# Top-k selection by radix search: bits as two whole numbers, counts shared by VectorE and ScalarE

## What was changed

The selection takes the bit pattern of each probability apart into two whole numbers, held as fp32: the upper 16 bits (`high`), searched for 7 rounds, and then the distance of `high` from what those rounds found times 65536 plus the lower 16 bits (`value`), searched for 8. In each round VectorE counts by compares the whole of one candidate and half of the elements of the second; ScalarE counts the third candidate and the other half of the second by sums of `Sign(bound - value)`, with bounds that lie between whole numbers. TensorE makes the three totals by three matmuls into one accumulation: a constant, VectorE's counts, and minus one half times ScalarE's sums. VectorE then counts how many totals reach 1024 and writes all six bounds of the next round with one instruction. The constants of the rounds change, two PSUM banks are used in turn, and three small tiles of the mixer become one.

```diff
-PAIRS_OF_BITS, HIGH_PAIRS = 15, 7
+HIGH_ROUNDS, LOW_ROUNDS = 7, 8
+ROUNDS = HIGH_ROUNDS + LOW_ROUNDS
+LOW_ONE = 65536.0
+BOUNDS = 6
...
-        q = N.sb("q", [P, B * P])
+        q, high, low, value = (N.sb(n, [P, B * P]) for n in ("q", "high", "low", "value"))
+        high_i, low_i = (N.sb(n, [P, B * P], I32) for n in ("high_i", "low_i"))
         mask = N.sb("mask", [P, B * P])
...
-        high = N.sb("high", [P, B * P], BF16)
-        reach = N.sb("reach", [P, 3, B * P])
-        reach_high = N.sb("reach_high", [P, 3, B * P], BF16)
-        cand = N.sb("cand", [P, 4], I32)
-        mix = N.sb("mix", [P, 4], I32)
-        got = N.sb("got", [P, 3], I32)
+        reach, signs = (N.sb(n, [P, B * P + B * P // 2]) for n in ("reach", "signs"))
+        bound, tried = (N.sb(n, [P, BOUNDS]) for n in ("bound", "tried"))
+        passed = N.sb("passed", [P, 3])
+        found = N.sb("found", [P, 1])
+        shift = N.sb("shift", [P, 1])
         cnt = N.sb("cnt", [P, 3])
+        cnt_v, cnt_s = (N.sb(n, [P, 3]) for n in ("cnt_v", "cnt_s"))
         lim = N.sb("lim", [P, 3])
...
+        HALF = B * P // 2
+        level = lambda n: n + 1 if n < HIGH_ROUNDS else n - HIGH_ROUNDS
+        offsets = lambda n: c["offsets"][:, BOUNDS * level(n):BOUNDS * (level(n) + 1)]
...
+                dve.memset(cnt_v[:], 0.0).then_inc(cnt_zeroed, 1)
+                dve.memset(cnt_s[:], 0.0).then_inc(cnt_zeroed, 1)
+                dve.wait_ge(cnt_zeroed, START + 2)
...
                 chain.link(dve, dve.tensor_copy(q[:], psQ[:]))
-                dve.tensor_copy(high[:], q[:].bitcast(BF16)[:, 1:2 * B * P:2]).then_inc(split_done, 1)
-                chain.link(dve, dve.tensor_copy(cand[:], c["pair_i"][:, 0:4]))
-                dve.wait_ge(split_done, START + 1)
-                for pair in range(PAIRS_OF_BITS):
-                    src, out = (high, reach_high) if pair < HIGH_PAIRS else (q, reach)
-                    for n in range(3):
-                        last = dve.tensor_scalar(out[:, n], src[:], cand[:, n:n + 1].bitcast(F32), None, ALU.is_ge, ALU.add,
-                                                 accum_out=cnt[:, n:n + 1])
-                    last.then_inc(cnt_ready, 1)
-                    dve.wait_ge(tot_ready, START + pair + 1)
-                    chain.link(dve, dve.scalar_tensor_tensor(got[:], tot[0][:, 0:3], float(CAP), c["pair_f"][:, 3 * pair:3 * pair + 3],
-                                                             ALU.is_ge, ALU.mult))
-                    chain.link(dve, dve.scalar_tensor_tensor(mix[:], c["pair_i"][:, 4 * pair + 4:4 * pair + 8], got[:, 0:1],
-                                                             cand[:, 3:4].to_broadcast([P, 4]), ALU.bitwise_xor, ALU.bitwise_xor))
-                    chain.link(dve, dve.scalar_tensor_tensor(cand[:], mix[:], got[:, 1:2], got[:, 2:3].to_broadcast([P, 4]),
-                                                             ALU.bitwise_xor, ALU.bitwise_xor))
-                kth = cand[:, 3:4].bitcast(F32)
-                dve.tensor_scalar(mask[:], q[:], kth, None, ALU.is_gt, ALU.add, accum_out=cnt[:, 0:1]).then_inc(gt_ready, 1)
-                chain.link(dve, dve.tensor_scalar(eq[:], q[:], kth, None, ALU.is_equal))
+                chain.link(dve, dve.tensor_scalar(high_i[:], q[:].bitcast(I32), 16, None, ALU.arith_shift_right))
+                dve.tensor_copy(high[:], high_i[:]).then_inc(value_ready, 1)
+                dve.tensor_copy(bound[:], offsets(0)).then_inc(bound_ready, 1)
+                dve.wait_ge(value_ready, START + 1)
+                for n in range(ROUNDS):
+                    src = high if n < HIGH_ROUNDS else value
+                    dve.wait_ge(bound_ready, START + n + 1)
+                    dve.tensor_scalar(reach[:, 0:2 * HALF], src[:], bound[:, 0:1], None, ALU.is_ge, ALU.add, accum_out=cnt_v[:, 0:1])
+                    dve.tensor_scalar(reach[:, 2 * HALF:3 * HALF], src[:, 0:HALF], bound[:, 1:2], None, ALU.is_ge, ALU.add,
+                                      accum_out=cnt_v[:, 1:2]).then_inc(cnt_ready, 1)
+                    if n == 0:
+                        chain.link(dve, dve.tensor_scalar(low_i[:], q[:].bitcast(I32), 65535, None, ALU.bitwise_and))
+                    if n == 1:
+                        chain.link(dve, dve.tensor_copy(low[:], low_i[:]))
+                    if n + 1 < ROUNDS and n + 1 != HIGH_ROUNDS:
+                        chain.link(dve, dve.tensor_scalar(tried[:], offsets(n + 1),
+                                                          bound[:, 5:6], None, ALU.add))
+                    dve.wait_ge(tot_ready, START + n + 1)
+                    chain.link(dve, dve.tensor_scalar(passed[:], tot[n % 2][:, 0:3], float(CAP), None, ALU.is_ge, ALU.add,
+                                                      accum_out=found[:]))
+                    steps = c["steps"][:, level(n):level(n) + 1].to_broadcast([P, BOUNDS])
+                    if n + 1 == HIGH_ROUNDS:
+                        chain.link(dve, dve.scalar_tensor_tensor(shift[:], steps[:, 0:1], found[:, 0:1], bound[:, 5:6], ALU.mult, ALU.add))
+                        chain.link(dve, dve.tensor_scalar(value[:], high[:], shift[:], LOW_ONE, ALU.subtract, ALU.mult))
+                        chain.link(dve, dve.tensor_tensor(value[:], value[:], low[:], ALU.add))
+                        dve.tensor_copy(bound[:], offsets(n + 1)).then_inc(bound_ready, 1)
+                    elif n + 1 < ROUNDS:
+                        dve.scalar_tensor_tensor(bound[:], steps, found[:, 0:1], tried[:], ALU.mult, ALU.add).then_inc(bound_ready, 1)
+                    else:
+                        chain.link(dve, dve.scalar_tensor_tensor(shift[:], steps[:, 0:1], found[:, 0:1], bound[:, 5:6], ALU.mult, ALU.add))
+                kth = shift[:]
+                dve.tensor_scalar(mask[:], value[:], kth, None, ALU.is_gt, ALU.add, accum_out=cnt[:, 0:1]).then_inc(gt_ready, 1)
+                chain.link(dve, dve.tensor_scalar(eq[:], value[:], kth, None, ALU.is_equal))
                 dve.tensor_tensor_scan(rank[:], c["one"].to_broadcast([P, B * P]), eq[:], 0.0, ALU.mult, ALU.add).then_inc(eq_ranked, 1)
                 dve.wait_ge(gt_counted, START + 1)
-                chain.link(dve, dve.tensor_scalar(lim[:, 0:1], tot[1][:, 0:1], -1.0, float(CAP), ALU.mult, ALU.add))
+                chain.link(dve, dve.tensor_scalar(lim[:, 0:1], tot[2][:, 0:1], -1.0, float(CAP), ALU.mult, ALU.add))
...
+                for n in range(ROUNDS):
+                    src = high if n < HIGH_ROUNDS else value
+                    act.wait_ge(bound_ready, START + n + 1)
+                    act.activation(signs[:, 0:2 * HALF], src[:], ACT.Sign, bias=bound[:, 4:5], scale=-1.0, accum_out=cnt_s[:, 2:3])
+                    act.activation(signs[:, 2 * HALF:3 * HALF], src[:, HALF:2 * HALF], ACT.Sign, bias=bound[:, 3:4], scale=-1.0,
+                                   accum_out=cnt_s[:, 1:2]).then_inc(signs_counted, 1)
                 act.wait_ge(prob_stored, START + 16)
...
-                for pair in range(PAIRS_OF_BITS):
-                    pe.wait_ge(cnt_ready, START + pair + 1)
-                    pe.matmul(tot[0][:, 0:3], c["same_expert"], cnt[:], start=True, stop=True).then_inc(tot_ready, 1)
+                pe.wait_ge(cnt_zeroed, START + 2)
+                for n in range(ROUNDS):
+                    to = tot[n % 2][:, 0:3]
+                    pe.matmul(to, c["ident"], c["halves"], start=True, stop=False)
+                    pe.wait_ge(cnt_ready, START + n + 1)
+                    pe.matmul(to, c["same_expert"], cnt_v[:], start=False, stop=False)
+                    pe.wait_ge(signs_counted, START + n + 1)
+                    pe.matmul(to, c["minus_half"], cnt_s[:], start=False, stop=True).then_inc(tot_ready, 1)
                 pe.wait_ge(gt_ready, START + 1)
-                pe.matmul(tot[1][:, 0:1], c["same_expert"], cnt[:, 0:1], start=True, stop=True).then_inc(gt_counted, 1)
+                pe.matmul(tot[2][:, 0:1], c["same_expert"], cnt[:, 0:1], start=True, stop=True).then_inc(gt_counted, 1)
...
-        mid, whole, whole_r, frac, base, kpair = (N.sb(n, [P, NCH]) for n in ("mid", "whole", "whole_r", "frac", "base", "kpair"))
+        mid, whole, base, kpair = (N.sb(n, [P, NCH]) for n in ("mid", "whole", "base", "kpair"))
+        whole_r = frac = mid
...
-FFN_CONSTS = ["ident", "same_expert", "rows_before", "one", "pair_i", "pair_f", "iota_p", "iota128", "iota8", "iota64", "Ws", "bs"]
+FFN_CONSTS = ["ident", "same_expert", "minus_half", "rows_before", "one", "halves", "offsets", "steps", "iota_p", "iota128", "iota8", "iota64", "Ws", "bs"]
...
-    low = 1 << np.arange(2 * PAIRS_OF_BITS - 2, -1, -2)
+    unit = 4.0 ** np.arange(LOW_ROUNDS - 1, -1, -1)
-        "pair_i": wide(np.append(low[:, None] * np.array([1, 2, 3, 0]), [0] * 4), np.int32),
-        "pair_f": wide((low[:, None] * np.array([1, 3, 1])).ravel(), np.float32),
+        "minus_half": -0.5 * same.astype(np.float32),
```

(21 more changed lines are left out.)

## What the kernel has to compute

```python
def _L0_ffn_ref(x, Ws, bs, W1, b1, W2, b2):
    N = B * S; E = Ws.shape[1]; k = int(CAPACITY_FACTOR * N / E)
    xf = x.reshape(N, D)
    route_prob = jax.nn.softmax(xf @ Ws + bs, axis=-1).T
    route_vals, routes = jax.lax.top_k(route_prob, k)
    xin = xf[routes]
    h = jax.nn.gelu(jnp.einsum('ekd,edf->ekf', xin, W1) + b1[:, None, :])
    out = jnp.einsum('ekf,efd->ekd', h, W2) + b2[:, None, :]
    out = out * route_vals[..., None]
    final = jnp.zeros((N, D), dtype=x.dtype).at[routes.reshape(-1)].add(out.reshape(-1, D))
    return final.reshape(B, S, D)

x = x + 0.5 * _L0_ffn_ref(_layernorm(x), ...)
x = x + _L0_attn_ref(_layernorm(x), ...)
x = x + 0.5 * _L0_ffn_ref(_layernorm(x), ...)
```

## The kernel as it stood

| | before |
|---|---|
| median of 3 runs | 1361.13 us (1359.96 to 1363.28) |
| profiled execution | 1357.42 us, span 1355.2 us |
| busy share | PE 69%, VectorE 53%, ScalarE 35%, GpSimd 32% |
| rounds of the first selection | 71.0 us on, granted clock of TensorE 1.00 |
| rounds of the second selection | 1051.14 to 1103.34 us, granted clock of TensorE 0.50 |
| in the 52 us from 1051 to 1103 | VectorE busy 40.2 us, PE 8.8 us, ScalarE and GpSimd 0 |
| the copy of the input to the output (second selection) | issued at 1043.0 us, landed 15.5 us later |

### One profiled run, no edit

One profiled execution on the slowest core, in us unless ns is written; L12 is line 12 of the kernel. 1 busy time (PEld: TensorE's weight loads), 2 busy tenths in 40 slices (PEclk: granted clock), 3 DMA queues, 4 the chain that ended last, 5 costly groups with the idle time before them and its releaser, 6 DMA issues. The chain is left out here.

```text
span 1355.2 us, 24573 instructions
## 1 busy us (share of the span) xinstructions
PE 933.3 (69%) x10136; PEld 694.8 (51%) x10136; DVE 716.4 (53%) x1541; ACT 479.6 (35%) x635; POOL 434.7 (32%) x298
## 2 busy tenths in 40 slices
PE   4711797798423369888989888988657118978873
PEld 4711565665311146756666656557456116656653
DVE  6577624331036658776785777563365775433210
ACT  2200122223146367657666755444221001321220
POOL 0000478888621200220102011000000005788885
PEclk9999988888756579989989999999955556988887
DMA  7440234333330101122112210310064402433332
GB/s 214 136 72 0 61 56 75 56 60 60 32 109 2 31 18 33 35 47 53 28 35 62 35 32 3 79 17 18 16 187 128 66 5 58 70 62 58 60 60 28
DMA packets 114553, 76.52 MB, mean 56 GB/s; under 512 B 26128, under 2 KB 109072, under 8 KB 114320
## 3 DMA queue, kind: packets, MB, share of 16 engines
q1 hardware_dynamic: 58864, 48.78, 13.6%
q0 software_dynamic: 22528, 17.32, 9.9%
q10 hardware_dynamic: 33056, 8.91, 3.4%
HBM read 44.97 MB, written 29.88 MB: 55 GB/s over the span
## 5 line engine op out<-in xcount | busy, mean ns | idle before, releaser
L508 POOL DMA_INDIRECT f_e_rows<-normed,f_e_idx x128 | 141.7, 1107 | 198.2 <-DVE f_e_idx L472 160.7
L550 ACT ACTIVATE f_e_hid<-f_e_psH,f_e_we 128x512 f32<-128x512 f32 x128 | 88.0, 687 | 232.4 <-PE f_e_psH L582 230.3
L480 DVE TENSOR_TENSOR f_e_res<-f_e_psO,f_e_we 128x512 f32<-128x512 f32 x32 | 22.1, 692 | 262.7 <-PE f_e_psO L592 262.7
L592 PE MATMUL f_e_psO<-f_e_we,f_e_hid 128*128 128x128 f32 x1024 | 139.5, 302 | 5.6 <-ACT f_e_hid L550 5.3
L582 PE MATMUL f_e_psH<-f_e_rowsT,f_e_we 128*128 128x512 f32 x256 | 142.0, 691 | 1.4 <-ACT f_e_rowsT L543 1.4
L592 PEld LDWEIGHTS f_e_psO<-f_e_we,f_e_hid 128*128 128x128 f32 x1024 | 135.6, 217 | 10.8 <-ACT f_e_hid L550 10.8
L521 POOL DMA_INDIRECT out<-f_e_res,f_e_idx x64 | 104.5, 1634 | 28.4 <-issue 18.3
L521 POOL DMA_INDIRECT x<-f_e_res,f_e_idx x64 | 104.6, 1635 | 27.9 <-issue 18.3
L582 PEld LDWEIGHTS f_e_psH<-f_e_rowsT,f_e_we 128*128 128x128 f32 x256 | 50.7, 217 | 69.4 <-ACT f_e_hid L550 42.3
L561 PE MATMUL f_e_psL<-f_e_ids,f_e_hot 128*128 128x16 bf16 x1024 | 66.7, 207 | 20.1 <-DVE f_e_hot L465 20.1
L386 PE MATMUL f_t_tot<-f_t_cnt,c_same_expert 128*128 128x3 f32 x60 | 17.6, 363 | 88.0 <-DVE f_t_reach L322 46.3
(11 more groups left out here) (230 smaller groups left out, 1888.5 us busy)
## 6 DMA issues: line engine op xcount, KB each, us to landing
f_e_we<-in_expert_w SPq DMA_DIRECT2D x16, 578.0 KB, 4.0
normed<-f_r_xn ACTq DMA_DIRECT2D x16, 512.0 KB, 3.4
f_r_xs<-in_x SPq DMA_DIRECT2D x8, 512.0 KB, 5.9
m_a<-x SPq DMA_DIRECT2D x8, 512.0 KB, 4.3
m_xin<-x SPq DMA_DIRECT2D x8, 512.0 KB, 4.7
m_Y<-m_YP SPq DMA_DIRECT2D x16, 256.0 KB, 3.8
m_X<-m_XP SPq DMA_DIRECT2D x64, 64.0 KB, 2.5
x<-m_xin SPq DMA_DIRECT2D x8, 512.0 KB, 3.2
```

The lines of the kernel that those rows point to most:

```text
L508: pool.indirect_dma_start(rows[k][:, n, :], None, normed[:, :], bass.IndirectOffsetOnAxis(idx[:, e, at:at + 1], 0)).then_inc(gathered[k], 16)
L550: act.activation(hid[k][:, f, :], psH[f % 2][:], ACT.Gelu_apprx_tanh, bias=we[e % 2][:, B1_AT + f:B1_AT + f + 1]).then_inc(hid_ready, 1)
L592: last = pe.matmul(psO[u % 2][:, n * P:(n + 1) * P], hid[u % 2][:, f, n * P:(n + 1) * P], we[e % 2][:, W2_AT + f * P:W2_AT + (f + 1) * P], ...
```

## Forecast, written ahead of the run

VectorE was taken to set the time around the change. Thirty rounds, each 0.93 us shorter, save 28 us; less 4 us added, 24 us off 1361.1 us gives 1337 us, between 1327 and 1348.

## Timing with the edit

The edit saved 1.3% of the run time.

The changed kernel takes 1343.04 us (median of 4 runs, 1341.29 to 1345.64) against 1361.29 us (4 runs, 1359.96 to 1363.28): 18.2 us less, a ratio of 0.9866 with a 95% interval of 0.9845 to 0.9887. That is a gain of 15 to 21 us. The time lies in the stated range; 24 us less had been forecast.

The account below looks back on a forecast made before the run.

Parts of the forecast that it names:

- That the selection bounds the kernel: Both selections: they stand between barriers and VectorE sets the time, so a shorter round shortens the kernel.
- ScalarE's pair of signs: Counting in each round: signs over 512 and 256, 0.63 and 0.37 us plus 0.15 us per accumulated sum, 1.3 us.
- the sum on TensorE: After the counts in each round: the first two matmuls hide behind ScalarE, the third still costs 0.7 us.
- The small steps: End of each round: a step with accumulated output 0.25 us, one writing the bounds 0.25, hand-overs 0.05.
- What was added outside the rounds: Per selection: one pass ahead (0.48 us), two between high and low rounds (0.48, 0.7), small steps 0.3; 4 us for both.
- The extraction of the low halves: In the selection: its passes fit into waits, so no time was added for it.
- For Sign: On ScalarE: the table for Sign fits into waits, so no time was added for it.
- 28 minus 4: Whole kernel: 28 us saved by thirty rounds of 2.55 us, each 0.93 less, minus 4 us added on the path.
- The case for a slower kernel: ScalarE's accumulation costs far more, its pair 2.5 us instead of 1.3: rounds 3.75 us, kernel 1373 us; slower 0.03.
- That the granted clock would matter little: Both selections: granted clock 1.0 in the first, 0.5 in the second, same length of round, so little effect.

## Looking back

### Why the prediction was right in direction and range, and 6 us too high in the gain

**The main cause, shown.** The kernel became 18.2 us faster (1361.3 to 1343.0) because VectorE and ScalarE count at the same time in a chain in which nothing overlaps from round to round. Until the last count is there one of the thirty rounds needs 1.31 us instead of 2.08 us, and the round as a whole 2.82 us instead of 3.48. The 0.66 us between the rounds are 0.77 us less of counting and 0.26 us less for the small steps, minus 0.37 us more for TensorE's sum with its hand-overs. With all three counts put back on VectorE and summed by one matmul, the whole numbers and the shorter update kept, the round was 3.32 us and the kernel took 1358.8 us, 1.8 us below the kernel before in an interval that includes no change at all. So the sharing carries most of the gain: 15.2 of the 16.1 us that the selections lost in the traces, nearly 16 of the 18 us by the times.

**That the selection bounds the kernel.** The forecast said that a shorter round shortens the kernel in full, since both selections stand between barriers. The two selections became 16.1 us shorter in the traces (73.0 us each to 65.0 and 64.9), and the kernel 18.2 us with an interval of 15 to 21. This held.

**ScalarE's pair of signs: 1.3 us forecast, 1.31 us measured.** The total is right by luck, as two misses cancel. The passes themselves, two signs over 512 and 256 elements, take 0.72 and 0.49 us, not 0.63 and 0.37: the rows of before from which they were read were a square without a bias per partition and a copy. The 0.15 us for each accumulated sum came from no row: each sum is read out by an instruction of its own of 0.19 us, but the first read-out is hidden, as the second sign starts 0.72 us after the first, and the last ends 0.10 us after its sign. So the passes cost 0.21 us more than forecast and the sums 0.20 us less. The Trainium skill, "ScalarE: Activation LUTs", section "What ACT_TABLE_LOAD costs", gives an ACTIVATE with a bias read per partition 280 ns + 0.833 ns per element, as an estimate 706 ns for 512 and 493 ns for 256 elements. The trace agrees for each of the two, with 722 and 492 ns.

**The step that failed: the sum on TensorE, 0.7 us forecast, 1.05 us measured.** The forecast had VectorE done after 1.1 us and ScalarE after 1.3 us, and let the matmul of VectorE's counts hide in between. The lead came out about as forecast, 0.16 us (counts at 1053.89, ScalarE's sums at 1054.05), but it is too short: the next matmul starts 0.45 us after this one, so the last one started only 0.35 us after the sums. Without the matmul of VectorE's counts (and so with other tokens for the experts) the round fell from 2.82 to 2.60 us and the two selections by 6.8 us; the kernel took 1335.9 us. That is 0.22 us a round, 6.6 of the 8 us by which thirty rounds fell short of the 28 us forecast for them. The rest is the hand-over from ScalarE to TensorE (0.14 us, where 0.06 us had been seen from VectorE) and the time from the start of the last matmul to the first small step, 0.70 us where the kernel before had 0.62. That is 0.71 us too with all counts on VectorE and a single matmul, so it doesn't come from the three matmuls. It goes with `tried`, the instruction by which VectorE prepares the next bounds between its counts and its wait: in the two rounds of a selection without it the time is 0.60 to 0.61 us. The cause was not tried. The Trainium skill, "TensorE: Matmul & The Clock Gate", section "Step-by-step: what each phase is for", says that matmuls stay in program order and only weight loads are pulled ahead. In the trace the last matmul starts behind the one for the counts in each of the rounds read (1053.95 and 1054.40 in one of them).

**The small steps: 0.55 us forecast with hand-overs, 0.46 us measured.** These are the step that compares the totals with 1024 and the one that writes the bounds. The round came to 2.82 us instead of 2.55: 0.35 more on TensorE, 0.01 more for the counts, 0.09 less here.

**What was added outside the rounds: 4 us forecast, 3.5 us measured,** 0.5 us ahead of the rounds and 1.36 us between the high and the low ones in each selection, less 0.1 us in the last round. The extraction of the low halves did fit into waits: the two rounds with its passes of 0.42 us take 2.82 us like the others. For Sign the trace has no table load at all.

**The sum.** 24 us had been 28 minus 4; it is 30 x 0.66 - 3.5 = 16.3 us by the traces and 18.2 us by the times; the 2 us between these two are within the spread of runs, and nothing in the traces accounts for them. The direction and the range held, the term for TensorE was too small. The case for a slower kernel, an accumulation that would cost ScalarE 1.2 us more for the pair, did not come: the two read-outs take 0.19 us each. That the granted clock would matter little also held: the rounds take 2.81 us in the first selection at a granted clock of 1.00 (2.4 GHz) and 2.82 us in the second at 0.50 (1.2 GHz).

### What to carry to other kernels

In a serial chain of count, sum and decide, splitting the count over two engines shortens the chain (here by 0.77 us a round until the last count), but parts dealt out evenly end at nearly the same moment and meet in the engine that sums them, where half of that was lost again. Price the matmul that is released first as part of the path unless its operands are there about one matmul earlier. An estimate from this trace is 0.4 us: 0.45 between two matmuls and 0.06 of hand-over, less the 0.14 of the other hand-over; no run varied the lead. It can be better to let one engine count longer if that leaves a single matmul: two counts on VectorE and one on ScalarE, all in one tile, took 1337.2 us against 1343.0, and its two selections were 4.9 us shorter. A pass over half of the elements cost 64% of a whole one on VectorE and 68% on ScalarE, which speaks against halves where whole candidates can be dealt out.

### What the runs showed of the hardware

- On VectorE a compare with an accumulated sum over 512 elements takes 0.743 us from bf16 and 0.743 us from fp32 (medians of 42 and 48 in the kernel before), and 0.476 us over 256 fp32 elements. A compare of 512 fp32 elements without the sum takes 0.484 us. So the whole numbers in fp32 cost the high rounds nothing against bf16, and half the elements cost 64% of the time.
- The read-out of an accumulator takes 0.08 us on VectorE and 0.19 us on ScalarE. It starts 0.08 to 0.10 us before the pass that it follows has ended, and the next pass starts with it on VectorE and 0.09 us after its start on ScalarE. So behind the last pass of a round it adds nothing on VectorE and 0.10 us on ScalarE.
- Two fp32 matmuls of 128x128 by 128x3 in a row, with different weights, start 0.43 to 0.45 us apart, at a granted clock of 1.00 as well as at 0.50.
- Where VectorE had the small instruction `tried` (a sum over 128x6 elements) between its counts and its wait, the time from the start of the last matmul's weight load to `passed` was 0.77 us; in the two rounds of a selection without it, 0.67 to 0.68 us. That is 0.1 us a round; what causes it was not tried.
